# Start-up and first sweeps of an LSTM and GRU solved by repeated sweeps: order of loads, preparation and first-state products, and one more 16-bit GRU sweep

### What is the reference?

```python
# layer 1: LSTM over 512 tokens, started from h0 = cond_1024, c0 = 0
z = x_t @ Wx + b + h @ Wh                     # ai, af, ao, ag
c = sigmoid(af) * c + sigmoid(ai) * tanh(ag)
h = sigmoid(ao) * tanh(c)
# banded attention (span 32) on the h, layer norm, x = x + that
# layer 2: GRU over x (video = cond_1024), h0 = 0
z = sigmoid(x_t @ W_z + h @ U_z + video @ C_z + b_z)
r = sigmoid(x_t @ W_r + h @ U_r + video @ C_r + b_r)
hh = tanh(x_t @ W + (r * h) @ U + video @ C + b)
h = (1 - z) * h + z * hh
# mixture of experts (8 experts, best 2, hidden 256) on the h, x = x + that
```

### Which lines change?

The load of Wh is queued right behind the two of x instead of after the arrival of the first. Of the split of the LSTM biases, two operations stay ahead of the LSTM and two become preparation steps. Preparation stands between the input product (l_ig) and the scan (l_c) of a step instead of behind the scan, and its operations are spread over more steps. The product of the first state with Wh is formed once, in fp32, in sweep 0 (before: 16-bit in sweep 1, taken out again and replaced by the fp32 one in sweep 5). exact_x comes one step earlier, and the condition products begin at step 18, behind the last exact_x. GpSimd makes the identity ahead of its other fills. The GRU has eight 16-bit sweeps of its 16 instead of seven.

```diff
--- before.py
+++ after.py
@@ -49,7 +49,7 @@
 KH = HID // 128
 PARTS = 3
 LSTM_ROUGH, LSTM_SWEEPS = 6, 13
-GRU_ROUGH, GRU_SWEEPS = 7, 16
+GRU_ROUGH, GRU_SWEEPS = 8, 16
 SETTLED = 2.0 ** -18
 FULL_SWEEPS = PARTS * T
 assert CH == 128 and KH == 2
@@ -101,7 +101,6 @@
         pick_gate = sb("pick_gate", [BROWS, NBIAS, CH], BF16)
         zeros = sb("zeros", [BROWS, CH], BF16)
         cond_rows = sb("cond_rows", [128, 3, BROWS])
-        cond16 = sb("cond16", [128, 1], F16)
         ident = sb("ident", [128, 128])
         ident16 = sb("ident16", [128, 128], BF16)
         neg_half = sb("neg_half", [128, NCH])
@@ -226,7 +225,6 @@
         warm_ready, warm_set = sem("warm_ready"), sem("warm_set")
         pool_step, consts_ready = sem("pool_step"), sem("consts_ready")
         setup_step = sem("setup_step")
-        lstm_bias_ready = sem("lstm_bias_ready")
 
 
         stage_sems = []
@@ -317,16 +315,9 @@
                 with eng.If_eq(flag, 0):
                     stages()
 
-        WH_PART0, WH_NEG, WH_REST, WH_PART1, WH_PART2 = 1, 3, 5, 6, 8
-        BIAS_SUM, BIAS_MEAN, WV, BIAS_ALL, BIAS_SPLIT = 10, 12, 13, 14, 18
-        GU_PART0, GU_NEG, X_LNB, GU_REST, GU_PART1, GU_PART2, U_NEG = 19, 20, 21, 22, 23, 24, 25
-
-        def split_bias(eng, link, src, rest, parts):
-
-            link(eng.tensor_copy(parts[:, :], src[:, :]))
-            link(eng.tensor_tensor(rest[:, :], src[:, :], parts[:, :], ALU.subtract))
-            link(eng.tensor_copy(parts[0:64, :], rest[0:64, :]))
-            link(eng.tensor_tensor(parts[0:32, :], rest[0:32, :], parts[0:32, :], ALU.subtract))
+        BIAS_REST, WH_PART0, LSTM_BIAS, WH_NEG, WH_REST, WH_PART1, WH_PART2 = 2, 4, 5, 6, 8, 9, 11
+        BIAS_SUM, BIAS_MEAN, WV, BIAS_ALL, BIAS_SPLIT = 13, 15, 16, 17, 21
+        GU_PART0, GU_NEG, X_LNB, GU_REST, GU_PART1, GU_PART2, U_NEG = 22, 23, 24, 25, 26, 27, 28
 
         @block.sync
         def _(sp):
@@ -335,7 +326,6 @@
 
             load(wx_x[:, 0:FIRST_COLS], t_in["wx_x"][:, 0:FIRST_COLS], first_in)
             load(wx_x[:, FIRST_COLS:], t_in["wx_x"][:, FIRST_COLS:], x_in)
-            sp.wait_ge(first_in, 16)
             load(wh[:, :], t_in["Wh"], wh_in)
             sp.wait_ge(wh_in, 16)
             load(rest[:, :], t_in["rest"], rest_in)
@@ -369,18 +359,19 @@
 
             pool.memset(ident[:, :], 0.0).then_inc(pool_step, 1)
             pool.memset(warm_rhs[:, :], 0.0).then_inc(warm_ready, 1)
+            pool.wait_ge(pool_step, 1)
+            pool.affine_select(out=ident[:, :], in_=ident[:, :], compare_op=ALU.not_equal, fill=1.0, base=0,
+                               pattern=[[-1, 128]], channel_multiplier=1).then_inc(pool_step, 1)
             for x in l_d + g_d + g_rough + [l_h, g_h]:
                 pool.memset(x[:, 0:1], 0.0)
             for x in l_rough:
                 pool.memset(x[:, 0:2], 0.0)
+            pool.wait_ge(pool_step, 2)
+            pool.tensor_copy(ident16[:, :], ident[:, :]).then_inc(consts_ready, 1)
+            pool.memset(neg_half[:, :], -0.5)
             pool.memset(cond_rows[:, :, :], 0.0)
             pool.memset(mask[:, :], 1.0 / float(D * SPAN) ** 0.5).then_inc(pool_step, 1)
-            pool.wait_ge(pool_step, 2)
-            pool.affine_select(out=ident[:, :], in_=ident[:, :], compare_op=ALU.not_equal, fill=1.0, base=0,
-                               pattern=[[-1, 128]], channel_multiplier=1).then_inc(pool_step, 1)
             pool.wait_ge(pool_step, 3)
-            pool.tensor_copy(ident16[:, :], ident[:, :]).then_inc(consts_ready, 1)
-            pool.memset(neg_half[:, :], -0.5)
 
             pool.affine_select(out=mask[:, :], in_=mask[:, :], compare_op=ALU.is_ge, fill=0.0, base=0,
                                pattern=[[1, WIDE]], channel_multiplier=-1).then_inc(pool_step, 1)
@@ -561,8 +552,9 @@
             dve.wait_ge(x16_ready, 2)
             dve.tensor_scalar(x16_neg[:, :], x16[:, :], -1.0, None, ALU.mult).then_inc(x16_neg_ready, 1)
             dve.wait_ge(small_in, 16)
-            split_bias(dve, link, bias, bias_rest, bias_parts)
-            dve.drain().then_inc(lstm_bias_ready, 1)
+            dve.tensor_copy(bias_parts[:, :], bias).then_inc(prep_step, 1)
+            dve.wait_ge(prep_step, 1)
+            dve.tensor_tensor(bias_rest[:, :], bias, bias_parts[:, :], ALU.subtract).then_inc(prep_step, 1)
 
             def lstm(k0, n, rough=0, beside={}):
                 for s in range(n + LAG):
@@ -597,6 +589,8 @@
                             dve.tensor_tensor(l_all_d[:, i, :], l_h[:, i * CH:(i + 1) * CH],
                                               l_rough[(rough - 1) % 3][:, i * CH + 1:(i + 1) * CH + 1],
                                               ALU.subtract).then_inc(l_all_d_ready, 1)
+                    if s in beside:
+                        beside[s]()
                     if s < n:
 
                         dve.wait_ge(l_ig_ready, s + 1)
@@ -605,26 +599,34 @@
                         dve.tensor_tensor_scan(l_c[:, j * CH:(j + 1) * CH], ifo[:, j, 1, :], ig[:, j, :],
                                                l_c[:, j * CH - 1:j * CH] if j else 0.0, ALU.mult,
                                                ALU.add).then_inc(l_c_ready, 1)
-                    if s in beside:
-                        beside[s]()
 
 
             def prep(ins):
                 ins.then_inc(prep_step, 1)
+
+            def bias_second():
+                dve.wait_ge(prep_step, BIAS_REST)
+                prep(dve.tensor_copy(bias_parts[0:64, :], bias_rest[0:64, :]))
+
+            def bias_third():
+                prep(dve.tensor_tensor(bias_parts[0:32, :], bias_rest[0:32, :], bias_parts[0:32, :], ALU.subtract))
 
             def wh_rounded():
                 dve.wait_ge(wh_in, 16)
                 prep(dve.tensor_copy(wh_parts[:, 0, :], wh[:, :]))
+
+            def wh_negative():
                 dve.wait_ge(prep_step, WH_PART0)
-                prep(dve.tensor_copy(cond16[:, :], cond))
                 prep(dve.tensor_scalar(wh_neg[:, :], wh_parts[:, 0, :], -1.0, None, ALU.mult))
 
             HALVES = [slice(0, 2 * D), slice(2 * D, 4 * D)]
 
-            def wh_left():
-                dve.wait_ge(prep_step, WH_PART0)
-                for at in HALVES:
+            def wh_left(half):
+
+                def step():
+                    at = HALVES[half]
                     prep(dve.tensor_tensor(wh_rest[:, at], wh[:, at], wh_parts[:, 0, at], ALU.subtract))
+                return step
 
             def wh_second():
                 dve.wait_ge(prep_step, WH_REST)
@@ -701,8 +703,8 @@
                 dve.wait_ge(x_in, 16)
                 prep(dve.tensor_scalar(x_lnb[:, :], xT, lnb, None, ALU.add))
 
-            PREPARE = {1: wh_rounded, 2: wh_left, 3: wh_second, 4: wh_third(0), 5: wh_third(1), 7: value_sum, 8: bias_sum,
-                       10: means, 12: centred, 21: all_biases, 22: bias_step(0), 23: bias_step(1), 24: bias_step(2),
+            PREPARE = {0: bias_second, 1: wh_rounded, 2: bias_third, 3: wh_negative, 4: wh_left(0), 5: wh_left(1), 7: wh_second,
+                       9: wh_third(0), 11: wh_third(1), 13: value_sum, 14: bias_sum, 15: means, 17: centred, 21: all_biases, 22: bias_step(0), 23: bias_step(1), 24: bias_step(2),
                        25: bias_step(3)}
             PREPARE_GRU = [gu_first, gu_negative, x_and_lnb], [gu_left, gu_second, gu_third, u_negative]
 
@@ -956,6 +958,8 @@
                     ins = mm(sums_of, w_neg[:, g * D:(g + 1) * D], old)
                 return ins
 
+            COND_FROM = 4 * NCH + 2
+
             def first_token(g):
                 mm(l_pre(0, g)[:, 0:1], wh[:, g * D:(g + 1) * D], cond)
 
@@ -978,8 +982,8 @@
                 for s in range(n):
                     k, j = k0 + s // NCH, s % NCH
                     lo = j * CH
-                    if rough and 0 <= s - 3 < 4 * NCH:
-                        exact_x(s - 3)
+                    if rough and NCH <= s < 4 * NCH + 2:
+                        exact_x(s - 2)
                     if k == 0:
 
                         if rough:
@@ -990,6 +994,13 @@
                             for g in range(4):
                                 ins = mm(l_pre(j, g), wx16[:, g * D:(g + 1) * D], x16[:, lo:lo + CH], start=(g == 0))
                             ins.then_inc(l_pre_ready, 1)
+                            if j >= 2:
+                                exact_x(j - 2)
+                            if j == NCH - 1:
+                                pe.wait_ge(small_in, 16)
+                                pe.wait_ge(wh_in, 16)
+                                for g in range(4):
+                                    first_token(g)
                         else:
                             gate_biases(j, start=True)
                             if s == 0:
@@ -1005,28 +1016,20 @@
                             pe.wait_ge(l_g_ready, s + 1 - NCH)
                             pe.wait_ge(l_ifo_ready, s + 1 - NCH)
                             if j == 0:
```

(26 more changed lines are left out.)

### What does the profiler show before the change?

The page is one execution under the profiler, slowest core; times in us unless marked ns, Lnnn a source line. Parts: engine busy times, 40 slices in busy tenths (PEclk is TensorE's granted clock), DMA queues, the critical chain, the costliest instruction groups (busy, mean ns, idle before and its releaser), DMA issues.

```text
span 141.3 us, 3653 instructions; the slowest of 8 cores (140.4 to 141.3 us)
## 1 busy us (share of the span) xinstructions
PE 117.4 (83%) x1128; PEld 88.0 (62%) x1128; DVE 124.2 (88%) x510; ACT 108.8 (77%) x448; POOL 9.5 (7%) x37
## 2 busy tenths in 40 slices
PE   5668999897877879998779788988889889999920
PEld 2257999694443447986636445866667667759920
DVE  1989899999999999984899999999999999997630
ACT  4366798888889886745899999989899997857700
POOL 7300000000000000012740000000000000000000
PEclk9996899999999999999986999999999999999995
DMA  4333595000000000000000000000000000000010
GB/s 119 110 93 146 144 308 151 5 0 5 2 0 0 0 5 2 0 5 2 0 0 0 2 5 0 2 5 0 2 0 0 5 0 2 2 0 5 0 30 5
DMA packets 2473, 4.11 MB, mean 29 GB/s; under 512 B 136, under 2 KB 1552, under 8 KB 2448
## 3 DMA queue, kind: packets, MB, share of 16 engines
q1 hardware_dynamic: 2304, 3.74, 8.8%
q10 hardware_dynamic: 144, 0.08, 0.4%
HBM read 3.76 MB, written 0.07 MB: 27 GB/s over the span
## 4 chain that ended last, share of the span: by engine, by line
PE 39%; DVE 32%; issue 12%; ACT 10%; POOL 1%; DVEq 1%; POOLq 0%
PE ps L944 39%; DVE g_new L777 8%; DVE l_d L592 4%; DVE g_d L797 3%; DVE g_rough L787 3%; DVE l_ig L585 3%; DVE g_rh L768 2%; DVE l_h L580 2%; ACT g_rz L498 2%; ACT g_rz L496 2%; ACT g_keep L499 2%; ACT g_cand L491 1%; DVE l_c L605 1%; ACT l_ifo L454 1%; DVE pick_gate L555 1%
## 5 line engine op out<-in xcount | busy, mean ns | idle before, releaser
L454 ACT ACTIVATE l_ifo<-ps 128x384 f32<-128x384 f32 (+1 forms) x52 | 25.1, 483 | 0.0
L496 ACT ACTIVATE g_rz<-ps 128x128 f32<-128x128 f32 (+1 forms) x64 | 18.1, 283 | 4.3 <-PE ps L944 2.3
L447 ACT ACTIVATE l_g<-ps 128x128 f32<-128x128 f32 (+1 forms) x52 | 14.5, 279 | 8.1 <-PE ps L944 5.4
L605 DVE TENSOR_TENSOR_SCAN l_c<-l_ifo,l_c,l_ig 128x128 f32<-128x128 f32 (+1 forms) x39 | 18.6, 476 | 0.7
L491 ACT ACTIVATE g_cand<-ps 128x128 f32<-128x128 f32 (+1 forms) x64 | 18.6, 291 | 0.7 <-PE ps L944 0.5
L944 PE MATMUL ps<-warm_rhs 128*128 128x384 bf16 (+1 forms) x67 | 17.6, 367 | 1.5 <-POOL warm_rhs L371 1.5
L499 ACT ACTIVATE g_keep<-ps 128x128 f32<-128x128 f32 (+1 forms) x64 | 18.5, 288 | 0.0
L498 ACT ACTIVATE g_rz<-ps 128x128 f32<-128x128 f32 (+1 forms) x64 | 17.9, 279 | 0.2 <-PE ps L944 0.2
L777 DVE TENSOR_TENSOR g_new<-g_rz,g_cand 128x128 f32<-128x128 f32 (+1 forms) x64 | 16.2, 253 | 0.6 <-ACT g_cand L491 0.4
L452 ACT ACTIVATE l_tc<-l_c 128x128 f32<-128x128 f32 (+1 forms) x52 | 15.9, 305 | 0.8 <-DVE l_c L605 0.8
L944 PE MATMUL ps<-g_d,gu_parts 128*128 128x128 bf16 x64 | 11.4, 224 | 4.1 <-DVE g_d L797 0.9
(11 more groups left out here) (182 smaller groups left out, 290.4 us busy)
## 6 DMA issues: line engine op xcount, KB each, us to landing
w<-in_W SPq DMA_DIRECT2D x1, 1024.0 KB
rest<-in_rest SPq DMA_DIRECT2D x1, 768.0 KB, 5.3
wx_x<-in_wx_x SPq DMA_DIRECT2D x1, 320.0 KB, 4.4
wh<-in_Wh SPq DMA_DIRECT2D x1, 256.0 KB, 2.6
wx_x<-in_wx_x SPq DMA_DIRECT2D x1, 192.0 KB, 4.4
small<-in_small ACTq DMA_DIRECT2D x1, 79.5 KB, 4.6
out<-sums SPq DMA_DIRECT2D x1, 64.0 KB, 1.6
w<-in_W SPq DMA_DIRECT2D x1, 0.5 KB
```

Of the source, the lines that this page charges most:

```text
L447: act.activation(cell[:, j, :], l_pre(j, 3), ACT.Tanh).then_inc(l_g_ready, 1)
L454: act.activation(ifo[:, j, :, :].rearrange("p g t -> p (g t)"), l_pre(j, 0, 3), ACT.Sigmoid).then_inc(l_ifo_ready, 1)
L496: act.activation(rz[:, j, 0, :], g_pre(j, 0), ACT.Sigmoid).then_inc(g_r_ready, 1)
L605: dve.tensor_tensor_scan(l_c[:, j * CH:(j + 1) * CH], ifo[:, j, 1, :], ig[:, j, :], l_c[:, j * CH - 1:j * CH] if j else 0.0, ALU.mult, ALU ...
```

### How long did it take before?

| | before |
|---|---|
| median of 3 runs | 142.73 us (142.57 to 142.87) |
| profiled execution | 143.1 us, span 141.3 us (core 7; cores 140.4 to 141.3) |
| mean granted TensorE clock of the cores | 0.961 to 0.982 |
| busy VectorE (DVE) | 124.2 us, 88% of the span |
| busy TensorE (PE) | 117.4 us, 83% |
| busy ScalarE (ACT) | 108.8 us, 77% |
| busy GpSimd (POOL) | 9.5 us, 7% |

### What was expected?

VectorE was taken to bound both recurrences. GRU 1.07 us plus LSTM 0.3 + 0.6 + 0.7 - 0.3 = 1.3 us gave 2.4 us, so 142.73 would become 140.3 us, range 139.1 to 141.5, with 0.92 for faster.

### Did it help?

Slower: a run takes 1.6% more time than it did.

The changed kernel takes 144.91 us (median of 4; before 142.65 us), a ratio of 1.0158 with a 95% interval of 1.0127 to 1.0189. Run again beside the later experiments it took 145.10 us against 143.01 us, 1.0151 (1.0120 to 1.0182). A gain of 2.4 us was forecast. Medians are of all executions; ratios leave out those in which a die ran at a lower clock, as in the one of 150.65 us (granted 0.82 to 0.87 on four cores), or that took over 1.5% more than the fastest of their kernel.

The account below looks back on a forecast made before the run.

Parts of the forecast that it names:

- take back 0.3 us: Start-up, 9 to 17 us: TensorE's lowered clock stays and may set the pace of sweep 1; 0.3 us taken off the gain.
- Wh is in SBUF sooner: Start-up load of Wh: it reaches SBUF sooner; named beside TensorE's idle time for wh_neg, with no size of its own.
- The first product 0.6 us earlier, net 0.3 us: LSTM start: with two of four bias-split operations moved behind, first input product starts about 0.6 us earlier; they take back some 0.3.
- Four waits for gates go, 0.6 us: LSTM: small matmuls vanishing or moving, and condition products no longer beside exact_x, remove about four 0.16 us waits, 0.6 us.
- the short gaps hidden, 0.7 us: LSTM steps: preparation between two dependent operations hides the gap between them, 0.05 us for each of some 14 steps, 0.7 us.
- TensorE's idle 1.4 us for the negative of Wh: Start-up: TensorE's idle 1.4 us for wh_neg goes; no separate term in the sum.
- A sweep of the GRU in 16 bits, 1.07 us: GRU: one of nine 32-bit sweeps becomes 16-bit, 3.84 to 2.77 us on VectorE, 1.07 us off, all on the path.
- The way to the other side: Lower clock lasts longer at start or returns in GRU; delayed scans; about 2.5 us, ending 142.9 us; chance of slower 0.04.

### Why was the prediction wrong?

**The cause of the slower time.** The change put TensorE on the path of the start-up, and in both traces of the changed kernel some of the eight cores ran TensorE at half rate (1.2 instead of 2.4 GHz) there, up to 14 us or later. Such a core ended at 141.8 to 143.1 us, 4 to 5.5 us behind an undisturbed core of the same kernel (137.6 us), where the slowest core of the kernel before ended at 141.3 us; the program waits for it, and in each of the eight executions at least one core ended above 141 us. Filling TensorE's stops with matmuls on zeros, and changing nothing else, took the kernel from 144.9 us to 142.05 us. Putting back two of the parts, the load of Wh that waits for the first part of x and the first-state product outside sweep 0, gave 141.57 us, a ratio of 0.9911 to the kernel before, with no core above 139.9 us.

**The step that failed: "take back 0.3 us" for the lower clock.** The prediction saw a granted 0.82 and 0.76 from 9 to 17 us on the slowest core of the kernel before, expected that dip to stay, and priced it at 0.3 us. The dip was a fall from 11.53 to 14.94 us; on the other core that had it, it cost 0.6 us by the third sweep (16.75 against 16.16 us). It did not stay: no core of the two traces of the changed kernel fell at that time. What hurt was a half rate from the first products on, which the clock column shows as 1.00. On a core that has it up to 17 us it costs 2.5 us in sweep 0 and 1.4 us in sweep 1, and 0.9 us of late x come before. In the kernel before three cores had it too, and it was cheap, as VectorE was the slower engine even so (busy 3.86 of 4.00 us from 8 to 12 us): one core ran at half rate from 5.7 to 13.9 us and was only 0.4 us late at its third sweep; with only the GRU part of the change six cores did so up to 9 to 11 us and lost nothing. The change made VectorE's part shorter, and with that took from TensorE the slack that hid its half rate. It also set new work there: eight fp32 products of one column, 1.81 us at half rate, ahead of the first gates of sweep 1. With them, in four traces, seven of nine cores that had not yet risen ahead of them rose at 14 to 17 us only; without them 13 of 14 had by 10.9 us. Three more cores had risen before 5 us and fell back at about 8 us, up to 15 us; as a core without these products did the same, they do not count for them. What holds the rate down is not settled by the runs.

The Trainium skill, "TensorE: Matmul & The Clock Gate", section "What's actually happening", says that TensorE's clock passes through a gate with two levels, 1.2 and 2.4 GHz, and that the monitor behind it runs on freely, so that the point of the rise depends on where the first matmul falls. The traces agree on the two levels (records of 0.5 and 1.0, and 0.74 and 0.44 us for the same pair of products), and that the late cores change from execution to execution fits the free-running monitor. They differ on the size: the page puts the spread at about half a microsecond either way, and on cores of one execution of the changed kernel the first rise is recorded at 4.37 and at 17.08 us. Its section "Seeing it yourself" warns that recorded clock events can be unreliable. No fault of that kind is seen here: the first record of the slowest core begins at 17.08 us, and the durations change between 16.65 us (0.65 us for the pair) and 17.89 us (0.46 us).

**"Wh is in SBUF sooner", counted as no cost.** Wh queued right behind x delayed the second part of x. It took 4.5 us from issue to landing on average over 32 cores of four profiled executions with that order, and 3.7 us over 16 cores of two with the changed start-up and the wait. Its copy on VectorE began at 5.8 us on average (4.97 to 6.95 us), against 5.0 us (4.81 to 5.85 us). TensorE then stops twice, and 16 of the 32 cores were at half rate at the second exact x product, against 1 of 16. Put back alone, the wait gave 143.5 us, 1.2% less than the change whole. The prediction asked only what an earlier Wh releases, not what it shares the queue with. The Trainium skill, "DMA: Bandwidth & Descriptors", section "Two DMAs through the same engine are not ordered", says that descriptors within one queue of one DMA engine start in order but are pipelined. The trace agrees that the two transfers overlap: on the slowest core the second part of x took 4.7 us to land and Wh, issued right behind it, 4.9 us, where Wh issued after the wait takes 2.7 to 3.0 us.

**"The first product 0.6 us earlier, net 0.3 us".** Right in kind, too small: on an undisturbed core the first scan starts at 6.43 us instead of 7.65 us, 1.2 us earlier. About 0.7 us of that the prediction missed: GpSimd makes the identity earlier, so VectorE's gate rows, which wait for it, start at 2.47 us instead of 3.22 us, and the copies of x follow:

```profile
3.22 0.18 DVE L552 TENSOR_REDUCE gate_rows<-ident 96x10 f32<-96x30 f32 x1 [2.06 <-POOL ident L382]
2.47 0.18 DVE L543 TENSOR_REDUCE gate_rows<-ident 96x10 f32<-96x30 f32 x1 [1.32 <-POOL ident L370]
```

(core 3 before, core 4 after). The same step uncovered the arrival of x: before, VectorE reached the copy of the second part at 5.5 us, when it had landed; now it is there first and waits 0.9 us on the slowest core, up to 2.1 us on another (execution of 145.2 us).

**"Four waits for gates go, 0.6 us" and "the short gaps hidden, 0.7 us".** Neither arrived in the sum. TensorE's idle 1.4 us for the negative of Wh, for which the sum had no term, is gone on an undisturbed core. From the first scan to that of the seventh sweep an undisturbed core took 22.6 us, as before (22.7 us). The sweeps 0 and 1 became 0.7 us shorter, 2 and 3 together 1.4 us longer. With the exact x product back to three steps behind, sweeps 2 and 3 fell from 4.01 us each to 3.46 and 3.24 us and the undisturbed cores to 136.3 us; the kernel took 142.92 us, 1.6% less than the change whole. The prediction priced the matmuls that vanish and not the one that moves: the exact product with x now waits 0.25 us in every second step for gates that ScalarE has not finished, and TensorE's whole queue waits behind it. The 0.7 us for preparation between product and scan were not measured by themselves, nor were the four waits.

**"A sweep of the GRU in 16 bits, 1.07 us".** This step held, somewhat smaller than forecast. The sweeps take 2.77 us and 3.85 us as before, and with this part alone the kernel took 142.19 us against 143.01 us, 0.9938 (0.9911 to 0.9966), the median core 0.9 us less. So the loss comes from the LSTM, its start-up above all, and is larger than the time shows: the GRU's gain is already in it.

**The way to the other side** was named with the right actor, a lower clock that lasts longer at the start, and mis-sized: 2.5 us and an end at 142.9 us were put beside chances of 0.04 for the same and 0.04 for slower, and the slowest core lost 4.8 us by LSTM sweep 4 to an undisturbed one. A loss that strikes single cores by chance strikes the slowest of eight nearly every time: 7 of 16 cores in two traces were at half rate at the second exact x product, and all eight executions had a core above 141 us. The prediction reasoned about one core.

### What carries over to other kernels?

Before moving work in a start-up, ask which engine has slack there and what that slack hides: here a half-rate TensorE and a late load cost little until VectorE's part got shorter. With eight cores in one metric, price each cost of chance as if it always happened, and read the spans of all cores before the page of one. A product moved ahead in an in-order queue costs its own wait for its inputs, on all that stands behind it.

### What was unexpected of the hardware?

- A clock column of 1.00 does not mean full rate at the start of a kernel: the record of a core begins with its first rise (17.08 us on one core), and the column counts what lies ahead as 1.00. The durations of equal matmuls show the level there (0.74 us for a pair of fp32 products that takes 0.44 us at full rate).
- The first rise to full rate falls anywhere from 4.4 us to 17.1 us in the same program, on other cores in each execution, and a core that rose at 4.4 us can be back at half rate from 7.8 to 14.6 us.
- Three matmuls on zeros of 384 columns between two real products, and one of 512 ahead of them, made 144.9 us into 142.05 us, although real work waits behind them; one of 48 cores was late even so.
